# Layer-norm affine folded into W2, and W1 as three half-width products, in a batched graph kernel

**Trace summary.** One profiled execution on the slowest core, in us unless ns is written; L12 is line 12 of the kernel. 1 busy time (PEld: TensorE's weight loads), 2 busy tenths in 40 slices (PEclk: granted clock), 3 DMA queues, 4 the chain that ended last, 5 costly groups with the idle time before them and its releaser, 6 DMA issues.

```text
span 1084.7 us, 16036 instructions
## 1 busy us (share of the span) xinstructions
PE 1069.7 (99%) x4368; PEld 798.7 (74%) x4368; DVE 767.0 (71%) x1765; ACT 398.8 (37%) x997; POOL 379.3 (35%) x763
## 2 busy tenths in 40 slices
PE   7999999999999999999999999999999999999998
PEld 3876868768687686876868778686786867767676
DVE  6857588585884858849588586885868757777564
ACT  3353513434134441435314353152531525226151
POOL 3632507224081340814309043180421804227010
PEclk9999999999999999999999999999999999999999
DMA  9530135210351103610046111370113701221001
GB/s 324 209 125 12 48 118 194 96 39 20 117 223 68 39 25 112 234 56 39 29 117 246 34 39 47 109 262 9 39 59 97 271 0 39 81 94 40 1 1 39
DMA packets 41730, 101.65 MB, mean 94 GB/s; under 512 B 5328, under 2 KB 21968, under 8 KB 40784
## 3 DMA queue, kind: packets, MB, share of 16 engines
q1 hardware_dynamic: 41680, 101.17, 27.1%
HBM read 92.74 MB, written 8.42 MB: 93 GB/s over the span
## 4 chain that ended last, share of the span: by engine, by line
PE 73%; POOL 13%; DVE 6%; issue 3%; ACT 3%; DMA 1%; SPq 0%; DVEq 0%; POOLq 0%; ACTq 0%
PE acc L340 25%; PE acc L429 10%; PE acc L409 10%; PE acc L367 9%; PE acc L397 6%; PE acc L399 5%; PE acc L377 5%; POOL s_sb L590 3%; POOL ve L558 3%; POOL s_sb L592 3%; PE tp L417 3%; POOL rstd L560 2%; ACT t_sb L467 2%; POOL neg_mean L557 1%; DVE H L645 1%
## 5 line engine op out<-in xcount | busy, mean ns | idle before, releaser
L340 PE MATMUL acc<-v_sb,H 128*128 128x512 f32 x1024 | 248.6, 399 | 5.5 <-DVE sum_sb L686 4.5
L340 PEld LDWEIGHTS acc<-v_sb,H 128*128 128x128 f32 x1024 | 190.7, 187 | 57.3 <-DVE sum_sb L686 8.0
L377 PE MATMUL acc<-zb,adjT_in 128*128 128x257 f32 x1024 | 224.6, 380 | 0.4 <-DVE zb L707 0.4
L377 PEld LDWEIGHTS acc<-zb,adjT_in 128*128 128x128 f32 x1024 | 193.5, 189 | 33.7 <-issue 3.8
L516 ACT ACTIVATE hnT<-tp,beta_sb,gamma_sb 128x128 f32<-128x128 f32 x256 | 96.2, 456 | 215.4 <-PE tp L417 214.1
L560 POOL TENSOR_TENSOR rstd<-ve,neg_half 128x1 f32<-128x1 f32 x192 | 125.0, 651 | 15.1
L558 POOL TENSOR_TENSOR ve<-t_mv,eps 128x1 f32<-128x1 f32 x64 | 12.1, 190 | 310.8 <-DVE t_mv L772 310.8
L340 PE MATMUL acc<-g_sb,HT 128*128 128x512 f32 x512 | 120.8, 395 | 0.0
L429 PE MATMUL acc<-w_sb,hnT 128*128 128x256 f32 x512 | 119.8, 379 | 0.0
L557 POOL TENSOR_TENSOR neg_mean<-zero,x_mv 128x1 f32<-128x1 f32 x64 | 24.0, 376 | 270.0 <-DVE x_mv L730 270.0
L409 PE MATMUL acc<-w_sb,fbuf 128*128 128x512 f32 x256 | 116.4, 592 | 0.0
(11 more groups left out here) (63 smaller groups left out, 1413.5 us busy)
## 6 DMA issues: line engine op xcount, KB each, us to landing
adj_in<-in_adj SPq DMA_DIRECT2D x64, 512.0 KB, 4.4
adjT_in<-in_adj_t SPq DMA_DIRECT2D x64, 512.0 KB, 3.6
x_sb<-in_x SPq DMA_DIRECT2D x32, 256.0 KB, 4.3
out<-s_sb SPq DMA_DIRECT2D x64, 128.0 KB, 1.7
fbuf<-in_x_t SPq DMA_DIRECT2D x7, 1024.0 KB, 4.8
wrow<-in_adj SPq DMA_DIRECT2D x8, 512.0 KB, 7.9
mean_row<-means SPq DMA_DIRECT2D x7, 512.0 KB, 3.6
w_sb<-in_w SPq DMA_DIRECT2D x3, 512.0 KB, 7.1
```

The lines of the kernel that those rows point to most:

```text
L340: last = nc.tensor.matmul(acc(key, t)[:, :], lhs[:, k, t * P:(t + 1) * P], rhs[:, k, :, :], start=(k == 0), stop=(k == NT - 1))
L377: last = nc.tensor.matmul(acc("A", i)[:, 0:F + 1], adjT_in[:, i % SLOTS, k, :], zb[:, k, :], start=(k == 0), stop=(k == NT - 1))
```

**Old kernel.**

| what | value |
|---|---|
| time, median of 3 (lowest to highest) | 1086.54 us (1085.79 to 1086.88) |
| profiled execution, its span | 1084.7 us |
| TensorE busy | 1069.7 us, 99% |
| TensorE weight loads (overlapped) | 798.7 us, 74% |
| VectorE busy | 767.0 us, 71% |
| ScalarE busy | 398.8 us, 37% |
| GpSimd busy | 379.3 us, 35% |
| granted TensorE clock, in tenths, all 40 slices | 9 |
| DMA | 101.65 MB, mean 94 GB/s |

**Computes.**

```python
# x [8,1024,256], adj [8,1024,1024], all fp32
h = max(layernorm(x), 0)                                   # over 256 features
deg = max(adj.sum(-1), 1e-6)
x = x + relu(concat([h, adj @ h / deg]) @ W.T)             # W [256,512]; stages Z and A
h = max(layernorm(x), 0)
H = (adj != 0);  B = 1 / H.sum(1);  D = 1 / (H @ adj[:, 0])
u = H @ (B * (H.T @ h))                                    # stages C1 and C2
t = relu(D * (u @ W1.T) + b1)                              # 256 -> 512, stage W1
t = (t - mean(t)) * rsqrt(var(t) + 1e-5) * gamma + beta    # over 512
y = t @ W2.T                                               # 512 -> 256, stage W2
out = D * (H @ (B * (H.T @ y))) + b2 + h + x               # stages C3 and C4
```

**Modification.** W1 is computed from halves: u is split on ScalarE into a high part and on VectorE into a rest and a scaled mix; W1 is split once, in graph 0. Each W1 tile is then three products with fp32r operands (two matmuls each, over the two halves of the 256 features) in two PSUM banks, which VectorE joins in two passes of 512 columns. ReLU of the tile moves from VectorE to ScalarE. Gamma and the centring are multiplied into W2 once, beta times W2 becomes a row, and the inverse deviation is applied to the W2 product, so transposes wait for the ReLU alone. The transposes follow W1 by one tile and W2 by two. GpSimd makes the low half of y for tiles 0 to 6. The C3 products of tiles 0 and 1 run over six source tiles ahead of W2 tile 7, and over the last two behind it. The next graph's input statistics move into C2. A graph now uses 68 banks in turn. Graph 0 is unrolled ahead of the loop on TensorE, ScalarE and VectorE.

The diff, cut; a line of "..." stands for what is left out, also for long runs of removed lines, which stand in the listing above. A line in a stretch of loops that begins with a blank is shared by both versions.

```diff
     order = [("Z", i) for i in range(NT)] + [("A", i) for i in range(NT)] + [("C1", i) for i in range(NT)]
     order += [("C2", c * FT + f) for c in range(chunks) for f in range(FT)]
-    for i in range(NT + T_LAG + 1):
+    for i in range(NT + 2):
         if i < NT:
-            order.append(("W1", i))
-        if i > T_LAG:
-            order.append(("W2", i - T_LAG - 1))
+            order += [("W1x", i), ("W1", i)]
+        if i >= 2:
+            order.append(("W2", i - 2))
     order += [("C3", i) for i in range(NT)] + [("C4", i) for i in range(NT)]
...
         def drained(b, key, i):
-            return b * PER + (NUM[key, i] + 1 + ACC_BANKS)
+            return (b + 1) * PER + (NUM[key, i] + 1)
         def bank_free(b, key, i):
-            return b * PER + (NUM[key, i] + 1)
+            n = NUM[key, i]
+            if n >= ACC_BANKS:
+                return (b + 1) * PER + (n - ACC_BANKS + 1)
+            last = max(m for m in range(PER) if m % ACC_BANKS == n)
...
+                    sp.wait_ge(acc_full, full(b, "A", NT - 1))
+                    sp.dma_start(zb[:, :, 0:F], x_t[b + 1].rearrange("p (i f) -> p i f", i=NT)).then_inc(xT_loaded, DMA)
                     sp.wait_ge(x1_ready, tile(b, NT - 1))
                     load_x(b + 1)
-                    sp.wait_ge(acc_full, full(b, "W1", NT - 1))
-                    sp.dma_start(fbuf[:, :], x_t[b + 1]).then_inc(xT_loaded, DMA)
...
+            def sum_weights():
+                pe.wait_ge(tp_drained, PAIRS + TP_BANKS)
+                pe.wait_ge(w12_loaded, 3 * DMA)
+                for d in range(DT):
+                    nc.tensor.matmul(tp_banks[0][:, 0:F], beta_cols[:, d, :], w2_raw[:, d, :],
+                                     start=(d == 0), stop=(d == DT - 1))
+                pe.wait_ge(ones_set, 2)
+                pe.wait_ge(w2_scaled, DT)
+                for d in range(DT):
+                    last = nc.tensor.matmul(tp_banks[0][:, F:2 * F], ones_sb[:, :], w2_sb[:, d, :],
+                                            start=(d == 0), stop=(d == DT - 1))
+                last.then_inc(sums_full, 1)
+            def step_w1(b, i, first):
+                if i % (NT // CH) == 0:
+                    pe.wait_ge(uT_ready, b * (CH * FT) + (i * P // 512) * FT + FT)
+                if first and i == 0:
+                    pe.wait_ge(w1_ready, 2)
+                take_bank(b, "W1x", i)
+                for f in range(FT):
+                    last = nc.tensor.matmul(acc("W1x", i)[:, :], uT[:, i, 2, f, :], w1_sb[:, 2, f, :],
+                                            start=(f == 0), stop=(f == FT - 1))
+                last.then_inc(acc_full, 1)
+                take_bank(b, "W1", i)
+                for h in range(2):
+                    for f in range(FT):
+                        last = nc.tensor.matmul(acc("W1", i)[:, :], uT[:, i, h, f, :], w1_sb[:, h, f, :],
+                                                start=(h == 0 and f == 0), stop=(h == 1 and f == FT - 1))
+                last.then_inc(acc_full, 1)
+            def transpose_t(b, j):
+                pe.wait_ge(tp_drained, hn_group(b, j) + 1)
+                pe.wait_ge(t_ready, tile(b, j))
+                for d in range(DT):
+                    last = nc.tensor.transpose(tp_banks[j % TP_BANKS][:, d * P:(d + 1) * P],
+                                               t_sb[:, j % 2, d * P:(d + 1) * P], ident_sb[:, :])
+                last.then_inc(tp_full, 1)
+            def step_w2(b, j):
+                take_bank(b, "W2", j)
+                pe.wait_ge(tp_drained, hn_group(b, j) + 1 + TP_BANKS)
+                for d in range(DT):
+                    last = nc.tensor.matmul(acc("W2", j)[:, 0:F], hnT[:, j % 2, d, :], w2_sb[:, d, :],
+                                            start=(d == 0), stop=(d == DT - 1))
+                last.then_inc(acc_full, 1)
...
+                if first:
+                    sum_weights()
+                for i in range(NT):
+                    step_w1(b, i, first)
+                    if first and i == 1:
+                        pe.wait_ge(w2_ready, DT + 1)
+                    if i >= 1:
+                        transpose_t(b, i - 1)
+                    if i >= 2:
+                        step_w2(b, i - 2)
+                step_w2(b, NT - 2)
+                transpose_t(b, NT - 1)
+                for t in range(2):
+                    take_bank(b, "C3", t)
+                    for k in range(NT - 2):
+                        if t == 0:
+                            pe.wait_ge(y_split, b * (NT - 1) + (k + 1))
+                        step("C3", t, k)
+                step_w2(b, NT - 1)
+                for t in range(2):
+                    for k in range(NT - 2, NT):
+                        if t == 0:
+                            if k < NT - 1:
+                                pe.wait_ge(y_split, b * (NT - 1) + (k + 1))
                             else:
...
+                                pe.wait_ge(last_split, b + 1)
+                        step("C3", t, k)
...
+                if first:
+                    act.wait_ge(w12_loaded, 3 * DMA)
+                    nc.scalar.activation(w1_sb[:, 0, :, :], w1_raw[:, :, :], ACT.Copy, scale=SPLIT).then_inc(w1H_ready, 1)
+                for c in range(CH):
+                    for f in range(FT):
+                        n = c * FT + f
+                        act.wait_ge(acc_full, full(b, "C2", n))
+                        nc.scalar.activation(uT[:, c * 4:c * 4 + 4, 0, f, :], acc("C2", n)[:, :].rearrange("p (i n) -> p i n", n=P),
+                                             ACT.Copy, scale=SPLIT).then_inc(uH_ready, 1)
+                for i in range(NT + 2):
+                    if i < NT:
+                        act.wait_ge(acc_drained, drained(b, "W1", i))
+                        nc.scalar.activation(t_sb[:, i % 2, :], t_sb[:, i % 2, :], ACT.Relu).then_inc(t_ready, 1)
+                    if 1 <= i <= NT:
+                        j = i - 1
                         act.wait_ge(tp_full, hn_group(b, j) + 1)
...
+                        if j >= 2:
+                            act.wait_ge(acc_full, full(b, "W2", j - 2))
+                        nc.scalar.activation(hnT[:, j % 2, :, :], tp_banks[j % TP_BANKS][:, :], ACT.Copy).then_inc(tp_drained, 1)
+                    if i >= 2:
+                        j = i - 2
+                        act.wait_ge(y_ready, tile(b, j))
+                        nc.scalar.activation(v_sb[:, j, 0, :], y_sb[:, j % 2, :], ACT.Copy).then_inc(y_hi_ready, 1)
...
-                for i in range(NT + T_LAG + 1):
+                if more:
+                    for i in range(NT):
+                        ln_x(b + 1, i)
+                        copy_mean(i)
+                for i in range(NT + 2):
                     if i < NT:
                         inverse_std(b, i, 2, t_mv, t_moments, t_ve, t_rstd)
-                    if more and i > T_LAG:
-                        ln_x(b + 1, i - T_LAG - 1)
-                        copy_mean(i - T_LAG - 1)
+                    if 2 <= i < NT + 1:
+                        j = i - 2
+                        pool.wait_ge(y_hi_ready, tile(b, j))
+                        nc.gpsimd.tensor_tensor(v_sb[:, j, 1, :], y_sb[:, j % 2, :], v_sb[:, j, 0, :].bitcast(F32),
+                                                ALU.subtract).then_inc(y_split, 1)
...
+            def split_w1():
+                dve.wait_ge(w12_loaded, 3 * DMA)
+                dve.wait_ge(w1H_ready, 1)
+                nc.vector.tensor_tensor(w1_raw[:, :, :], w1_raw[:, :, :], w1_sb[:, 0, :, :].bitcast(F32),
+                                        ALU.subtract).then_inc(w1_rest, 1)
+                for d in range(DT):
+                    nc.vector.tensor_scalar(w2_sb[:, d, :], w2_raw[:, d, :], gamma_sb[:, d:d + 1], None,
+                                            ALU.mult).then_inc(w2_scaled, 1)
+                dve.wait_ge(w1_rest, 1)
+                nc.vector.tensor_scalar(w1_sb[:, 1, :, :], w1_raw[:, :, :], HALF, None, ALU.mult).then_inc(w1_ready, 1)
+                nc.vector.scalar_tensor_tensor(out=w1_sb[:, 2, :, :], in0=w1_raw[:, :, :], scalar=-HALF,
+                                               in1=w1_sb[:, 0, :, :].bitcast(F32), op0=ALU.mult,
+                                               op1=ALU.add).then_inc(w1_ready, 1)
+            def center_w2():
+                dve.wait_ge(sums_full, 1)
+                for d in range(DT):
+                    nc.vector.scalar_tensor_tensor(out=w2_sb[:, d, :], in0=tp_banks[0][:, F:2 * F], scalar=-1.0 / D,
+                                                   in1=w2_sb[:, d, :], op0=ALU.mult, op1=ALU.add).then_inc(w2_ready, 1)
+                nc.vector.tensor_copy(c2_sb[:, :], tp_banks[0][:, 0:F]).then_inc(w2_ready, 1)
+            def split_u(b, c, f):
+                n = c * FT + f
+                dve.wait_ge(uH_ready, b * (CH * FT) + (n + 1))
+                top = uT[:, c * 4:c * 4 + 4, 0, f, :].bitcast(F32)
```

(141 more changed lines are left out.)

62 lines of the change are left out of this document (15 added, 47 removed).

**Effect.** The edit cost 6.3% of the run time.

| | before | after |
|---|---|---|
| time, median | 1086.16 us | 1154.45 us |
| profiled span | 1084.7 us | 1152.4 us |
| TensorE busy | 1069.7 us | 1078.2 us |
| mean granted TensorE clock | 1.000 | 0.982 |

The change makes the kernel slower: the ratio is 1.0631, with a 95% interval of 1.0618 to 1.0644. I had forecast the direction, but 1154.45 us lies above the range of 1113 to 1148 us.

What follows compares the result with a forecast made beforehand. The prediction took TensorE to bound the kernel and summed 1086.5 - 20 (W1) + 27 (Z) + 23 (first transpose) + 13 (C3) + 6 (graph 0) = 1135, put at 1132 us for overlap, 80% range 1113 to 1148 us.

Steps and rivals of the forecast that it cites:

- TensorE bounds the kernel: Whole kernel: TensorE is busy 1069.7 of 1084.7 us, so what it saves or newly waits for is what counts.
- W1 saves about 20 us: W1 products: three fp32r matmuls cost 0.70 us against 0.86 for one fp32, saving about 20 us over 128 products.
- Z waits 3.8 us at seven boundaries: Graph boundaries: Z tile 0 takes the bank of C4 tile 6, drained late by VectorE; 3.8 us each, 27 us.
- The first transpose waits 3 us in eight graphs: W stage: only two W1 tiles (2.8 us) cover a chain of some 5.8 us; 3 us each, 23 us.
- C3 waits 1.6 us: C3's last source tile: three steps after W2 tile 7, covered by one matmul; 1.6 us, 13 us in all.
- Graph 0 costs 6 us, 3.5 for summing the weights and 3 for the wait for the centred W2: Graph 0: eight fp32 matmuls sum the weights, 3.5 us, and TensorE waits about 3 us for centred W2.
- each wait was priced by its idle time alone: Sum of the forecast: the waits of Z, first transpose and C3 entered as 27, 23 and 13 us.
- the prediction's sum of 1135: Whole kernel: 1086.5 - 20 + 27 + 23 + 13 + 6 = 1135 us.
- the figure 3 us under the sum for overlap between waits: Whole kernel: a little overlap between the waits put the forecast at 1132 us, under the sum of 1135.

**Why the prediction was right in its direction and too low in size.**

**The main cause, shown.** The change raised the number of PSUM bank uses in a graph from 60 to 68, and since the banks go round in sixes, the first Z product of the next graph now takes the bank of C4 tile 6 where it had taken that of tile 2. VectorE drains the C4 tiles late, because it builds masks for the next graph between them. With the banks alone put back, the changed kernel took 1115.9 us instead of 1154.4, so this one piece of numbering is 38.6 of the 68.3 us (35 to 42, by the spread of that kernel's times); with the banks alone altered in the kernel before, that one went from 1086.6 to 1130.8 us.

**TensorE bounds the kernel: right.** It was busy 1069.7 of 1084.7 us before, and the slowdown is its new idle time (59.2 us more) and its longer busy time (8.5 us more).

**W1 saves about 20 us: right for the steps, not for the whole.** A W1 tile went from 1.72 to 1.38 us, 21.8 us over 64 tiles. With all the new order mended, however, TensorE was busy only 8.7 us less than before. 3.3 us of the difference are the weight sums and 1.7 us a low clock in graph 0; W2's matmuls were busy 3.6 us longer (123.4 against 119.8), and some 4.5 us are open.

**Z waits 3.8 us at seven boundaries: right.** It was 3.87 us, 27.0 us in all. The end of VectorE's drain was read off the trace of before (417.36 less 413.46 is 3.9 us there), and it moved along with C4: tile 6 is drained 18.8 us after C4 begins in both kernels.

**The first transpose waits 3 us in eight graphs: right in its place, a little high.** It was 2.81 us in six graphs, 1.6 in the last, which has no next graph's statistics, and 1.3 in graph 0, 19.7 us and not 23 (eight times 3 would be 24). The chain was as counted: split, statistics, two joining passes and ReLU, with only 2.8 us of W1 ahead of them, where four W1 tiles had stood ahead of the first transpose (and five ahead of the first W2 product).

**C3 waits 1.6 us: right.** The wait was 1.5 us, 12.0 us in all, and with ten matmuls in place of one between the last W2 tile and the first use of its result it was gone.

**Graph 0 costs 6 us, 3.5 for summing the weights and 3 for the wait for the centred W2: half right.** The sums took 3.3 us. The wait did not appear: behind the sums TensorE waited 1.3 us, for the ReLU of its first tile, which is counted with the transposes. The wait for the centred W2 came, with 3.8 to 4.6 us, once the front of the W stage was reordered.

**The step that failed: each wait was priced by its idle time alone.** The sum had no term for what TensorE does after a wait. The granted clock falls to 0.50 behind the 3.87 us waits of Z (all seven) and behind five of the six 2.81 us waits of the transposes, and each time 1.7 us of clock is lost; a wait of 1.5 us cost nothing more than itself. That is 20.5 us. Filling the two long waits with useless matmuls, with everything else kept, held the clock at 1.00 and took the kernel from 1154.4 to 1135.1 us. The clock term and the prediction's sum of 1135 make 1155, beside 1154.4 measured, but so close a match is luck: the waits and sums in it were 7 us too high (69 against 62.0) and the saving of W1 2 us too low, and against these stand 3.1 us that it lacked and some 4 us that are not placed. The 3.1 us are at the end of the W stage, where two W2 products now follow each other and the second waits for its weights. I had also put the figure 3 us under the sum for overlap between waits, which the trace doesn't show.

The Trainium skill, page "TensorE: Matmul & The Clock Gate", section "Part 1: The HAM clock gate (the "warmup" mystery)", says that "the default state is throttled, and activity releases the throttle", and that the length of the slow stretch varies from run to run with where the work begins. The trace agrees: the clock fell from 1.00 to 0.50 behind idle time and rose again with work, the same 2.81 us wait at the transposes of the changed kernel lowered it in graph 3 and not in graph 1, and behind the same 3.87 us wait Z took 1.5 to 1.8 us longer at some boundaries and 2.5 to 2.8 at others in two of the altered kernels.

**Is the three-product W1 itself to blame? No.** With every product and pass of the change kept and only the order and the banks mended, the kernel took 1087.8 us beside 1087.2 before, a ratio of 1.0008 (0.9998 to 1.0017). So all but some 1 us of the slowdown was order and numbering. That the mended kernel isn't faster either comes from what is left. Graph 0 takes 142.3 us where it took 135.7: it has the 3.3 us of weight sums, a wait of 3.8 us for the centred W2 and 1.7 us of low clock behind that, less W1's saving. The other seven graphs together are only 5.8 us shorter, 0.5 to 0.9 us for most of them where 2.7 of W1 are saved: C2 starts 0.5 us later, which the shifted banks brought, and in graph 3, where I read it, most of the rest is lost at the first two transposed tiles and at the weights of W2 tile 6.

**What to carry to other kernels.**

When the number of uses of a rotating buffer changes, write down for each stage whose buffer it now takes, above all across the loop's edge, and compare that with when the old user is drained: in the kernel before, with its banks alone renumbered, no engine's work changed, and it took 44.2 us longer. Where TensorE is 99% busy, price a new wait of 3 to 4 us at about half as much again: in these kernels, once TensorE was at work, the clock fell behind every wait of 3.8 us or more and behind nine of twelve of 2.8, and Z took 1.5 to 2.8 us longer for it. And when a step is moved on one in-order engine, follow its result into the queues of the others: two small statistics moved back by two tiles kept VectorE waiting 13.5 us for GpSimd, and taking them earlier gave 6.3 us of the kernel's time.

**What the runs showed of the hardware that I had not expected.**

- A wait's clock cost isn't fixed: behind the same 3.87 us wait Z took 1.7 to 1.8 us longer at all seven boundaries of the changed kernel, but 2.7 us longer at four of seven with the front of the W stage reordered, and 2.5 to 2.8 at five of seven in the kernel before with altered banks. So with the clock restored behind the waits at the transposes, TensorE's busy time fell by 2.5 us only.
- How often the clock falls differs between executions of one kernel: the changed kernel with its banks put back took 1112.6 to 1120.1 us in four of them, at mean clocks of 0.998 to 0.991.
- Added matmuls made the kernel faster: 16 ahead of Z and 12 ahead of the first transpose, in waits of 3.87 and 2.81 us, gave back 19.3 us.
